# First layer's main product in 32x32 tiles, matrices without zeros, relu and squares over four banks

## The diff under test

- `p13` holds the 32x32 matrices side by side, 256 columns for each of P1 and P3 and no zeros, a quarter of the bytes. Place a of the partitions holds matrix 8a + k, as before.
- `layer0` issues 32 matmuls of 32x32 by 256 columns in place of 8 of 128x128 by 256. Matrix k = 4u + j of place a now goes to bank 4 + a, partitions 32j to 32j + 31, half u. It waits for relu of the whole chunk ahead.
- `row_factors` takes the sums over columns of P1 (once formed ahead of the loop in CTC) into the same product: 4 matmuls of 256 columns and 32 of 32 columns, for 8 of 128. ScalarE copies them to CTB (`copy_rows`), where VectorE added CTC.
- `relu` and `relu_squares` work on 2048 columns at once, except in the last chunk.
- `add_rows` comes ahead of the sums of chunk ch + 3.
- The core's own x is loaded once more, as XOWN, in the order of the new output.

```diff
@@ -119,19 +119,19 @@
...
-        JUNK = sb("JUNK", [P, CHUNK // 2], BF16)
+        JUNK = sb("JUNK", [P, CHUNK], BF16)
-        P13 = sb("P13", [P, 2, WB, P])
+        P13 = sb("P13", [P, 2, WB, H])
+        XOWN = sb("XOWN", [P, CHUNK])
-        CTC = sb("CTC", [P, 2 * P])
...
@@ -216,7 +216,7 @@
         def GATE3(s):
-            return P13[:, s, :, :].rearrange("p k n -> p (k n)")
+            return XOWN[:, TOK * s:TOK * (s + 1)]
...
@@ -282,6 +282,7 @@
             sp.dma_start(P13[:, :, :, :], p13).then_inc(sem("p_loaded"), 16)
             for ch in range(2, NCH):
                 load_x(ch)
+            sp.dma_start(XOWN[:, :], xown).then_inc(sem("xown_loaded"), 16)
             sp.dma_start(KC[:, :, :], consts).then_inc(sem("kc_loaded"), 16)
             sp.dma_start(BC[:, :], bcols).then_inc(sem("bc_loaded"), 16)
             sp.dma_start(WT[:, :, :], wmats).then_inc(sem("w_loaded"), 16)
...
@@ -400,58 +401,69 @@
 
 
 
-            def relu(ch, u):
-                n = 2 * ch + u
-                act.wait_ge(sem("relu_mm"), n + 1)
+            def relu(ch):
+                act.wait_ge(sem("relu_mm"), ch + 1)
                 if ch > 0:
-                    act.wait_ge(sem("relu_sq"), n - 1)
-                nc.scalar.activation(R[:, 1024 * u:1024 * (u + 1)], unit(2 + u), ACT.Relu,
-                                     accum_out=xs[:, 0, n:n + 1]).then_inc(sem("relu_done"), 1)
-
-            def relu_squares(ch, u):
-                n = 2 * ch + u
-                if n < 2 * NCH - 1:
-                    act.wait_ge(sem("relu_done"), n + 1)
-                else:
-                    act.wait_ge(sem("last_relu"), 1)
-                if n > 0:
-                    act.wait_ge(sem("relu_sq"), n)
-                nc.scalar.activation(JUNK[:, :], R[:, 1024 * u:1024 * (u + 1)], ACT.Square,
+                    act.wait_ge(sem("relu_sq"), ch)
+                nc.scalar.activation(R[:, :], ps[:, 4:8, :].rearrange("p a n -> p (a n)"), ACT.Relu,
+                                     accum_out=xs[:, 0, ch:ch + 1]).then_inc(sem("relu_done"), 1)
+
+            def last_relu():
+                act.wait_ge(sem("relu_mm"), NCH)
+                act.wait_ge(sem("relu_sq"), NCH - 1)
+                nc.scalar.activation(R[:, 0:1024], unit(2), ACT.Relu,
+                                     accum_out=xs[:, 0, NCH - 1:NCH]).then_inc(sem("relu_done"), 1)
+
+            def last_squares(u):
+                act.wait_ge(*((sem("last_relu"), 1) if u else (sem("relu_done"), NCH)))
+                act.wait_ge(sem("relu_sq"), NCH - 1 + u)
+                n = NCH - 1 + u
+                nc.scalar.activation(JUNK[:, 0:1024], R[:, 1024 * u:1024 * (u + 1)], ACT.Square,
                                      accum_out=xs[:, 1, n:n + 1]).then_inc(sem("relu_sq"), 1)
+
+            def copy_rows(ch):
+                act.wait_ge(sem("ct_mm"), ch + 1)
+                if ch >= 2:
+                    act.wait_ge(sem("relu_mm"), ch - 1)
+                nc.scalar.activation(CTB[:, ch % 2, :], ps[:, 2 + (ch + 1) % 2, 256:512], ACT.Copy
+                                     ).then_inc(sem("ctb_ready"), 1)
+
+            def relu_squares(ch):
+                act.wait_ge(sem("relu_done"), ch + 1)
+                if ch > 0:
+                    act.wait_ge(sem("relu_sq"), ch)
+                nc.scalar.activation(JUNK[:, :], R[:, :], ACT.Square, accum_out=xs[:, 1, ch:ch + 1]).then_inc(sem("relu_sq"), 1)
 
             squares(0)
             squares(1)
             mean_squares(0)
             deviations(0)
-            act.wait_ge(sem("ctc_mm"), 1)
-            nc.scalar.activation(CTC[:, :], ps[:, 4, 0:2 * P], ACT.Copy).then_inc(sem("ctc_ready"), 1)
             mean_squares(1)
             deviations(1)
             squares(2)
             squares(3)
+            copy_rows(0)
             mean_squares(2)
             deviations(2)
             for ch in range(NCH):
+                if ch > 0:
+                    copy_rows(ch)
                 if 0 < ch < NCH - 2:
                     mean_squares(ch + 2)
-                if ch > 0:
-                    relu_squares(ch - 1, 0)
-                if 0 < ch < NCH - 2:
                     deviations(ch + 2)
                 if 0 < ch < NCH - 3:
                     squares(ch + 3)
                 if ch > 0:
-                    relu_squares(ch - 1, 1)
-                relu(ch, 0)
+                    relu_squares(ch - 1)
                 if ch < NCH - 1:
-                    relu(ch, 1)
-
-            relu_squares(NCH - 1, 0)
-            relu_squares(NCH - 1, 1)
+                    relu(ch)
+            last_relu()
+            last_squares(0)
+            last_squares(1)
 
             nc.scalar.preload_act_table_set("silu_and_others")
             act.wait_ge(sem("bn_coef"), 1)
-            act.wait_ge(sem("relu_sq"), 2 * NCH)
+            act.wait_ge(sem("relu_sq"), NCH + 1)
             RV = R[:, :].rearrange("p (k b c) -> p k b c", k=WB, b=XCH)
             for s in range(NS):
                 for half in range(2):
...
@@ -467,8 +479,8 @@
...
-                    nc.scalar.activation(XBS[:, s, :].rearrange("p (h a k) -> p k a h", h=H, a=W4)[:, 4 * j:4 * (j + 1)],
-                                         ps[:, 2 * unit_of("xt", s) + j, :].rearrange("p (k a h) -> p k a h", k=4, a=W4),
+                    nc.scalar.activation(XBS[:, s, :].rearrange("p (h f j) -> p f j h", h=H, j=W4)[:, 4 * j:4 * (j + 1)],
+                                         ps[:, 2 * unit_of("xt", s) + j, :].rearrange("p (f j h) -> p f j h", f=4, j=W4),
...
@@ -613,6 +625,8 @@
                    ALU.mult).then_inc(sem("a_ready"), 1)
 
             def means(ch):
+                if ch >= 1:
+                    dve.wait_ge(sem("ctb_ready"), ch)
                 STT(MEAN0[:, ch % 2, :], mean_sq(ch)[:, 0, :], -1.0,
                     R64[:, ch % 2, :].rearrange("p (n t) -> p n t", t=2)[:, :, 0], ALU.mult, ALU.mult
                     ).then_inc(sem("mean_ready"), 1)
...
@@ -649,15 +663,6 @@
                 m = MEANS[:, ch % 2, :].rearrange("p (b o) -> p b o", o=1).to_broadcast([P, XCH, WB])
                 STT(SUMA[:, ch % 2, :].rearrange("p (k m) -> p m k", m=32)[:, 0:XCH, :], m, 2.0, csum, ALU.mult, ALU.add
                     ).then_inc(sem("suma_ready"), 1)
-
-            def factors0(ch):
-                dve.wait_ge(sem("ct_mm"), ch + 1)
-                if ch == 0:
-                    dve.wait_ge(sem("ctc_ready"), 1)
-                if ch >= 2:
-                    dve.wait_ge(sem("relu_mm"), 2 * (ch - 1))
-                TT(CTB[:, ch % 2, :], ps[:, 2 + (ch + 1) % 2, 256:512], CTC[:, :], ALU.add).then_inc(sem("ctb_ready"), 1)
-
 
             dve.wait_ge(sem("x_loaded0"), 16)
             TT(SQ[:, 0, CHUNK // 2:CHUNK], X[:, 0, CHUNK // 2:CHUNK], X[:, 0, CHUNK // 2:CHUNK], ALU.mult
...
@@ -677,13 +682,8 @@
                 if ch > 0:
                     if ch + 1 < NCH and not filling:
                         pairs(ch + 1)
-                    if ch == 2:
-                        factors0(ch - 1)
                     if ch < NCH:
                         scaled_rows(ch)
-                    if ch != 2:
-                        factors0(ch - 1)
-                    if ch < NCH:
                         means(ch)
                     if filling:
                         both_channels(ch - 1)
...
@@ -720,14 +720,13 @@
 
 
 
-            n = 2 * NCH - 1
-            half = R[:, 1024 * (n % 2):1024 * (n % 2 + 1)]
-            dve.wait_ge(sem("relu_mm"), n + 1)
-            dve.wait_ge(sem("relu_sq"), n - 1)
-            TS(half, unit(2 + n % 2), 0.0, None, ALU.max).then_inc(sem("last_relu"), 1)
+            half = R[:, 1024:2048]
+            dve.wait_ge(sem("relu_mm"), NCH)
+            dve.wait_ge(sem("relu_sq"), NCH - 1)
+            TS(half, unit(3), 0.0, None, ALU.max).then_inc(sem("last_relu"), 1)
...
@@ -740,11 +739,13 @@
                 op1=ALU.subtract, reverse1=True).then_inc(sem("bn_coef"), 1)
 
             RV = R[:, :].rearrange("p (k b c) -> p k b c", k=WB, b=XCH)
-            OV = XV(NCH - 1).rearrange("p b k c -> p k b c")
+            OV = XOWN[:, :].rearrange("p (k b c) -> p k b c", k=WB, b=XCH)
 
             def residual_x(s, half):
                 v, o = (u[:, 4 * half:4 * (half + 1), BH * s:BH * (s + 1), :] for u in (RV, OV))
                 dve.wait_ge(sem("bn_applied"), 2 * s + half + 1)
+                if (s, half) == (0, 0):
+                    dve.wait_ge(sem("xown_loaded"), 16)
                 TT(v, v, o, ALU.add).then_inc(sem("x1_ready"), 1)
 
             def half_stats(v, j):
...
@@ -1034,34 +1035,40 @@
 
             def layer0(ch):
                 pe.wait_ge(sem("a_ready"), ch + 1)
+                if ch >= 1:
+                    pe.wait_ge(sem("relu_done"), ch)
+                for u in range(2):
+                    for j in range(W4):
+                        for a in range(W4):
```

(99 more changed lines are left out.)

## The computation

```python
# _gn(x): 32 groups of 2 channels, mean and variance over H, W and the group
A = _gn(x)                                     # batch, n (row h), i (column w), t (channel)
A1 = jnp.einsum('noi,bint->bont', P1, A)       # noi: P1 and P3 are 32 x 32 x 32
A3 = jnp.einsum('noi,bin->bon', P3, A.mean(-1))
y = jax.nn.relu(A1 + 0.1 * A3[..., None])
mean, var = y.mean(axis=(0, 2, 3), keepdims=True), y.var(axis=(0, 2, 3), keepdims=True)
x = x + (y - mean) * jax.lax.rsqrt(var + BN_EPS) * gamma[None, :, None, None] + beta[None, :, None, None]
```

## Baseline

| what | before |
|---|---|
| time, median of 3 runs (lowest to highest) | 269.29 us (269.12 to 275.38) |
| the profiled execution: its own time | 270.9 us |
| its span on the slowest core (cores 264.0 to 269.3) | 269.3 us |
| busy: PE, PEld, DVE, ACT, POOL | 224.0, 143.0, 165.9, 134.5, 47.2 us |
| granted TensorE clock of the eight cores | 0.92 to 0.96 |
| chain that ended last, by engine | PE 44%, DVE 20%, ACT 16%, issue 12%, DMA 5% |

### One profiled run, no edit

How to read it: one execution, slowest core, us unless ns; L and a number is a source line. 1 busy time by engine, 2 the same in 40 slices (tenths; PEclk the granted TensorE clock), 3 DMA queues, 4 the chain that set the end, 5 groups by cost and what they waited for, 6 DMA issues and landing times.

```text
span 269.3 us, 5501 instructions; the slowest of 8 cores (264.0 to 269.3 us)
## 1 busy us (share of the span) xinstructions
PE 224.0 (83%) x2060; PEld 143.0 (53%) x2060; DVE 165.9 (62%) x268; ACT 134.5 (50%) x207; POOL 47.2 (18%) x30
## 2 busy tenths in 40 slices
PE   5559899998886299989799699799789959991992
PEld 5237466665664274554364234563358949960430
DVE  1258999887974464411433882885687334998643
ACT  1424578766866653506534413003389999102153
POOL 0049322290000000000000000000622700020013
PEclk9977999999999559959999999889999997997799
DMA  6995443806940000000000000000004593000003
GB/s 175 268 320 193 159 157 102 338 5 91 203 100 2 0 0 0 2 2 0 0 5 0 4 0 0 0 0 2 0 1 126 95 205 60 2 4 0 0 37 119
DMA packets 15737, 18.71 MB, mean 69 GB/s; under 512 B 9168, under 2 KB 13392, under 8 KB 14432
## 3 DMA queue, kind: packets, MB, share of 16 engines
q1 hardware_dynamic: 15712, 18.37, 25.2%
HBM read 17.25 MB, written 1.11 MB: 68 GB/s over the span
## 4 chain that ended last, share of the span: by engine, by line
PE 44%; DVE 20%; ACT 16%; issue 12%; DMA 5%; POOL 1%; DVEq 1%; SPq 0%; ACTq 0%; POOLq 0%
PE ps L1002 44%; ACT BANDS L540 7%; DMA P<-p 5%; DVE WORK L923 2%; DVE VAR L605 2%; DVE WORK L928 2%; ACT BANDS L525 2%; DVE CSUM L641 1%; ACT WORK L464 1%; DVE st L751 1%; ACT R L408 1%; DVE WORK L611 1%; ACT R L459 1%; DVE LS L945 1%; DVE sums L816 1%
## 5 line engine op out<-in xcount | busy, mean ns | idle before, releaser
L1002 PE MATMUL ps<-WORK,WT 128*128 128x512 f32 x136 | 66.9, 638 | 11.4 <-DVE WORK L968 5.5
L1002 PEld LDWEIGHTS ps<-WORK,WT 128*128 128x128 f32 x136 | 26.3, 203 | 44.7 <-issue 44.1
L464 ACT ACTIVATE WORK<-ps,BC 128x1024 f32<-128x1024 f32 x24 | 26.7, 1114 | 43.0 <-PE ps L1002 43.0
L1002 PE MATMUL ps<-BANDS 128*64 128x128 f32 x576 | 35.8, 285 | 4.7 <-DMA BANDS<-band 3.2
L1002 PEld LDWEIGHTS ps<-BANDS 128*64 128x64 f32 x576 | 34.8, 179 | 6.3 <-issue 6.0
L1002 PE MATMUL ps<-WORK,P 128*128 128x256 f32 x128 | 31.4, 401 | 1.7 <-ACT R L408 1.6
L1002 PEld LDWEIGHTS ps<-WORK,P 128*128 128x128 f32 x128 | 25.2, 201 | 7.7 <-issue 4.1
L408 ACT ACTIVATE R<-ps 128x1024 f32<-128x1024 f32 x15 | 15.2, 1019 | 11.8 <-PE ps L1002 11.8
L342 POOL TENSOR_TENSOR gm<-gm,mhalf 128x1 f32<-128x1 f32 x6 | 3.3, 548 | 97.2 <-DVE gm L772 97.2
L1002 PE MATMUL ps<-WORK,SHARE 128*32 128x256 f32 x256 | 16.5, 383 | 3.6 <-DMA WORK<-xall 1.9
L540 ACT ACTIVATE BANDS<-ps 64x512 f32<-64x512 f32 x32 | 19.2, 599 | 0.3
(11 more groups left out here) (139 smaller groups left out, 312.7 us busy)
## 6 DMA issues: line engine op xcount, KB each, us to landing
WORK<-xall SPq DMA_DIRECT2D x8, 1024.0 KB, 7.9
BANDS<-band SPq DMA_DIRECT2D x8, 192.0 KB, 5.5
WT<-wmats SPq DMA_DIRECT2D x1, 1344.0 KB, 10.5
BANDS<-band SPq DMA_DIRECT2D x8, 160.0 KB, 4.6
P<-p SPq DMA_DIRECT2D x1, 1024.0 KB, 14.2
BANDS<-band SPq DMA_DIRECT2D x8, 128.0 KB, 5.0
P<-grow_rows SPq DMA_DIRECT2D x2, 512.0 KB, 5.3
out<-WORK SPq DMA_DIRECT2D x4, 256.0 KB, 2.0
```

Of the source, the lines that this page charges most:

```text
L464: nc.scalar.activation(dst, unit(unit_of(job, s)), ACT.Silu, bias=BC[:, bias:bias + 1]).then_inc(out_of(job, s)[0], 1)
L1002: return nc.tensor.matmul(o, lhsT, rhs, start=start, stop=stop)
```

## Expected

TensorE and VectorE were taken as nearly full in the first layer, with ScalarE closing the ring after the change. Savings of 3 us over five chunks, 2 at the end and 2.5 at the start took 269.3 to 261.8 us, between 256.5 and 266.5.

## Measured

The edit cost 3.5% of the run time.

The time is 280.22 us (median of 4 runs, 279.46 to 281.6) against 269.59 us for the kernel before, measured beside it: a ratio of 1.035, 95% interval 1.0285 to 1.0415. The profiled execution took 279.54 us.

The account below looks back on a forecast made before the run.

Parts of the forecast that it names:

- the start: First layer up to chunk 1's product: smaller matrices land earlier and the sums through CTC go; counted as 2.5 us saved.
- the rounds and the end together: First layer's five chunks, 3 us saved, and its last main product with added rows, 2 us saved.
- what follows the first layer: Later layers, forecast as untouched apart from one layout, with no time change counted.
- 64 records need about 1.0 us if all places overlap; I put 1.2 for 3.69: Main product of a first-layer chunk on TensorE: sixteen places overlapping, 1.2 us put for 3.69.
- row factors go from 16 records to 72, perhaps 0.4 us more: Row factors of a first-layer chunk on TensorE: more records, costing perhaps 0.4 us more.
- the 16 ns: Time per 32x32 record, from 512 later records filling 8.1 us; basis for 64 records needing about 1.0 us.
- The new ring: First-layer chunk cycle closed by ScalarE, with VectorE's variance and clamp between: 7.4 us with handovers, 0.6 us less than before.
- the last thing awaited: Matrices at the kernel's start, landing after 14.24 us; a quarter the size and no CTC sums should save 2 to 4 us.
- counted it as even: GpSimd at the start: scaling shrinks, memsets stay; the 3.03 us clamp may give 1 us back or take it.
- The named way to the slow side: First layer: tiles do not overlap and product, added rows and relu form an unbroken ring; 275 us, slower chance 0.04.
- a ring of 9 us: First-layer chunk without tile overlap: product 3.7, added rows 1.2, relu 2.05 us, plus waiting copy, squares and sums.

## Afterwards

### Why the prediction was wrong

The prediction was 261.8 us, 2.8% faster; the kernel takes 280.22 us, 3.5% slower. The main cause is that TensorE came to the end of its fetched instructions. The tiles raise its records from 82 to 186 a chunk (64 for 16 in the main product, 72 for 16 in the row factors). Every core of the changed kernel then has 5.2 to 7.7 us of gaps in the first layer that no instruction released, and the kernel before has none. They come at the same counts of matmul records on all cores (579, 703, 827 and then 1197 or 1323), 123 to 126 records to a block, and each gap of 0.3 us or more ends 1.1 to 1.8 us after a 16 KB packet of the instruction queue has ended. With only the row factors' 32 small products made into 4 wide ones (the column sums of seven of the eight matrices are left out for it), nearly the same TensorE time in 56 records fewer, the gaps fell from a median of 6.6 to 1.4 us per core and the time from 280.2 to 271.3 us, a ratio of 1.001 (0.998 to 1.004) to the kernel before.

By the median core, the start is 2.2 us longer and not 2.5 us shorter as forecast, the rounds and the end together are 3.0 us longer (57.9 us for 54.9) and not 5 us shorter, and what follows the first layer is 1.8 us longer where nothing was forecast. The gaps account for the last two; the start is a second step that failed.

Point by point:

- The step that failed is "64 records need about 1.0 us if all places overlap; I put 1.2 for 3.69" and "row factors go from 16 records to 72, perhaps 0.4 us more". Records were given a cost of time on the engine alone. The time on the engine was nearly right: 1.49 us for the main product, and 1.2 us for the row factors where they took 0.64, so 0.5 us more. What the sum put at nothing is that they must be fetched. The sign stood in the very row that gave the 16 ns, the 512 records of 32x32 tiles in the second layer with "1.0 <-issue 1.0": TensorE waited there in the middle of them for nothing that the profile shows. The kernel before has 1.0 to 1.3 us of it there on all eight cores; the changed kernel, with its blocks cut elsewhere, has two such gaps, 2.8 to 3.4 us per core together. With the wide row factors it is one of 1.0 to 1.5 us again. These gaps account for the 1.8 us behind the first layer.
- By the Trainium skill, Runtime: NRT & Kernel Launch, section on instruction fetch mechanics, an engine's instructions are refilled in blocks of 16 KB, 256 instructions, by a DMA queue of its own, while the block before it is run. The 124 records (248 with their loads, and waits) and the 16 KB packets agree. The page calls the cost of a boundary mostly hidden; here it is not, with gaps of up to 3.9 us, and the measurement decides.
- A long gap costs more than itself. On the six cores where the gap at record 827 was 2.0 to 3.1 us, the sums of a chunk behind it took 3.2 to 3.6 us, at a mean granted clock of 0.50 to 0.58 (the lower level, 1.2 GHz, for most of it); on the two cores where it was 0.6 and 0.7 us they took 1.93 us at 1.00.
- The new ring was right where no gap fell: forecast 7.4 us a chunk with ScalarE in it, measured 7.2 us in the changed kernel from chunk 1 to chunk 2 and 7.2 to 7.4 with the wide row factors, for 8.04 before. With the gaps, the median of the next two rounds is 9.7 and 11.2 us. In the kernel with wide row factors and late memsets, the stretch from chunk 1's product to the batch norm's product lasts 50.6 us for 54.9 before: 4.3 us of the 5 us forecast for rounds and end together.
- The start was forecast to give 2.5 us, as the matrices were the last thing awaited, and cost 2.2 (31.8 to 34.0 us, start of chunk 1's product). The first product does begin 1.2 us earlier (17.8 us for 18.9, median) and not 2 to 4, as it then waits for VectorE's scaled chunk; on core 0 it begins at 16.96 us for 17.25. From there to chunk 1's product it takes 16.2 us for 13.2. The matrices did land earlier, and so GpSimd's memsets began earlier, into VectorE's first clamps; the prediction had named this and counted it as even. Moving the memsets behind the clamps brought the changed kernel from 1.035 to 1.018, and chunk 1's product to 32.8 us, 15.2 us behind the first. For what is left there are two candidates: TensorE on core 0 of the changed kernel had a granted clock of 0.50 from 18 to 24 us, with 2.57 us of idle time in it, where the kernel before had 1.00 on that core; and relu over all four banks has to end before chunk 1's product may begin. These two were read from the traces and not tried.
- The named way to the slow side was that the tiles do not overlap and a ring of 9 us closes. It had a chance of 4%. The time lands on that side but not by that way: the tiles overlap, 1.49 for 3.69 us.
- That `add_rows` moved ahead of the sums is no cause: put back, the kernel took 279.95 us, and its undisturbed round was longer, 7.80 for 7.21 us. Nor is the second load of x: issued later, it left 281.79 us.

The start with GpSimd, core 0. Before, VectorE's clamp of chunk 1 runs beside GpSimd's scaling, ahead of the memsets:

```profile
15.38 4.15 POOL L313 TENSOR_SCALAR P<-P 128x1024 f32<-128x1024 f32 x1 [14.22 <-DMA P<-p]
...
18.41 0.23 DVE L605 TENSOR_SCALAR VAR<-VAR 128x128 f32<-128x128 f32 x1
...
19.48 6.86 POOL L326 MEMSET BANDS<- 128x4032 f32 x2
```

After, the memsets run from 13.84 to 20.70 us, the clamp ends with them, and TensorE waits 2.57 us for what follows from it:

```profile
13.84 6.86 POOL L327 MEMSET BANDS<- 128x4032 f32 x2
...
17.32 3.45 DVE L617 TENSOR_SCALAR VAR<-VAR 128x128 f32<-128x128 f32 x1
...
21.46 1.07 PE L1003 MATMUL ps<-P,PLUS 32*32 32x256 f32 x8 [2.57 <-DVE SUMA L664]
```

VectorE's product of 2.29 us at 14.53 us ran beside the first memset without delay, so not every instruction of VectorE is held. The Trainium skill, SBUF — State Buffer, section "Who interferes with whom", tells of a port pair that VectorE and GpSimd share under an exclusive lock held for a whole instruction. The clamp that ends with the memset agrees with it, and so does one of 0.85 us on core 4 before, which ends 0.1 us after GpSimd's scaling; the clamps of 0.23 us in the midst of the scaling on cores 0 and 6 before do not, and there the measurement decides.

A gap's length follows mostly when its packet begins. In the 35 gaps the packet began from 2.3 us before TensorE ran dry to 0.7 us after it, and took 0.9 to 1.8 us, in one case 2.3; in five of the six gaps of 2.8 us or more it began 0.5 to 0.7 us after TensorE had run dry, in the sixth 0.1 us before. What stays open is why a packet begins so late. On core 1 of the changed kernel the gap of 1.58 us at 46.16 us came with the data queues idle, and the one of 2.28 us at 59.49 us began with them full.

### What to carry to other kernels

Count the instructions of a change as well as its engine time. Where a stretch of TensorE becomes many short matmuls in a row (here 138 records in 3.4 us), look for "issue" before a record in the middle of a group, and count the records between two such gaps; if the count repeats, compare with the times of the instruction queue's packets. Here fewer and wider instructions took the loss away, and another order did not; but the wide form that was measured leaves out seven matrices' sums, and one that computes them all was not tried. And ask of everything that arrives earlier which instruction it starts, and with what that one then collides.

### What the runs showed of the hardware

- Sixteen 32x32 tiles with 256 columns each do overlap: 64 records in 1.49 us, 23 ns each, where 16 records of 128x128 with the same work took 3.69 us.
- The gaps of TensorE at whole blocks of 124 matmul records, in the first layer: none with 82 records in a round of 8.04 us; 0.8 to 3.7 us per core, and none on one core, with 162 in such a round, of which 16 take 3.69 us; 5.2 to 7.7 us per core with 186, of which 138 take 3.4 us.
- TensorE went on 1.1 to 1.8 us after the end of a 16 KB instruction packet in each of the 35 gaps of 0.3 us or more in the first layer of the changed kernel.
- TensorE gaps of 2.0 to 3.1 us on six cores were followed by sums of 3.2 to 3.6 us, at a mean granted clock of 0.50 to 0.58; gaps of 0.6 and 0.7 us on the other two by sums of 1.93 us at 1.00.
- A clamp of 128x128 on VectorE took 0.23 us alone and up to 3.5 us when it began beside a GpSimd memset, and ended with that; a two-input product of 2.29 us beside the same memset was not held.
